# One maximum instruction over even and unpaired scores, and 64x64 matmul tiles for the scores with 144 added adjacency columns

## What was changed

The single keys' maximum goes away. Even and single scores lie side by side in two neighbouring banks (932 columns), and one instruction adds the differences to them and takes the maximum; the buffer of differences is 932 wide, zero behind the pairs, and that instruction writes its sums back to PSUM. All its scores are made behind its predecessor's end. Score matmuls and the adjacency's addition are split in two of 64 output rows, and the columns with added adjacency go from 120 to 144, GpSimd's from 722 to 698.

```diff
+DIFFW = N - PAIRS
-ADDED = 120
+ADDED = 144
-        diff = [sb(f"diff{b}", [P, LEAD_PAIRS]) for b in range(2)]
+        diff = [sb(f"diff{b}", [P, DIFFW]) for b in range(2)]
...
             n, a = pairs_of(m), t_ps if first and m % 2 else s_ps
-            return (a[:, 0, 0:n], a[:, 1, 0:n], a[:, 2, 0:N - 2 * n]), 2 if first or m == TILES + 1 else 1
+            rest = a[:, 1:3, :].rearrange("p b c -> p (b c)")
+            return (a[:, 0, 0:n], rest), 2 if first or m == TILES + 1 else 1
...
-            def single_maximum(h, s):
+            def key_maximum(h, s):
                 m = TURN[h, s]
-                dve.wait_ge(singles_ready, m + 1)
-                nc.vector.reduce_max(part_max[h % 2][:, s, 1:2], max_ps(m)[0][2], AX_X).then_inc(singles_maxed, 1)
-
-            def pair_maximum(h, s):
-                m = TURN[h, s]
-                dve.wait_ge(evens_ready, m + 1)
+                dve.wait_ge(rest_ready, m + 1)
                 dve.wait_ge(relu_ready, m + 1)
-                d = diff[m % 2][:, 0:pairs_of(m)]
-                nc.vector.tensor_tensor_reduce(out=d, in0=max_ps(m)[0][1], in1=d, scale=1.0, scalar=LOWEST, op0=ALU.add, op1=ALU.max,
-                                               accum_out=part_max[h % 2][:, s, 0:1]).then_inc(pairs_maxed, 1)
+                dve.wait_ge(tail_zeroed, 2 + min(2, max(0, m + 1 - len(FIRST_MAXIMA))))
+                rest = max_ps(m)[0][1][:, 0:N - pairs_of(m)]
+                nc.vector.tensor_tensor_reduce(out=rest, in0=rest, in1=diff[m % 2][:, 0:N - pairs_of(m)], scale=1.0, scalar=LOWEST, op0=ALU.add, op1=ALU.max,
+                                               accum_out=part_max[h % 2][:, s:s + 1]).then_inc(keys_maxed, 1)
...
-                    if ahead:
-                        single_maximum(*ahead)
                     if pairs:
-                        pair_maximum(*pairs)
+                        key_maximum(*pairs)
...
+            def score(out, keys, moving):
+                for side in GROUPS:
+                    ins = mm(out[side:side + SCORE_ROWS, :], keys[:, side:side + SCORE_ROWS], moving, start=True, stop=True)
+                return ins
...
+            def rest_scores(h, s):
+                m = TURN[h, s]
+                (_, rest), ago = max_ps(m)
+                if m >= ago:
+                    pe.wait_ge(keys_maxed, m - ago + 1)
+                n = pairs_of(m)
+                cut = 2 * n + BANK - n
+                g = GROUPS[0]
+                score(rest[:, BANK:N - n], max_queries(h, s, g), k_ops[h % 3][g:g + MAX_ROWS, cut:N])
+                g = GROUPS[1]
+                ins = score(rest[:, 0:n], max_queries(h, s, g), k_ops[h % 3][g:g + MAX_ROWS, 0:2 * n:2])
+                if n < BANK:
+                    ins = score(rest[:, n:BANK], max_queries(h, s, g), k_ops[h % 3][g:g + MAX_ROWS, 2 * n:cut])
+                ins.then_inc(rest_ready, 1)
...
-                g = GROUPS[c == 1 or c == 2 and quiet]
-                rows = slice(g, g + SCORE_ROWS)
-                ins = mm(bank[:, 0:w], k_ops[h % 3][rows, t::TILES], q_ops[h % 3][rows, c0:c0 + w], start=True, stop=c != 1)
+                for side in GROUPS:
+                    g = (GROUPS[1] - side, side, GROUPS[1])[c]
+                    rows = slice(g, g + SCORE_ROWS)
+                    ins = mm(bank[side:side + SCORE_ROWS, 0:w], k_ops[h % 3][rows, t::TILES][:, side:side + SCORE_ROWS], q_ops[h % 3][rows, c0:c0 + w],
+                             start=True, stop=c != 1)
...
-                    ins = mm(t_ps[:, 1, ADDED_AT - c0:w], ident_half[0:ROWS, :], adj_halves[0:ROWS, t, part * ADDED:(part + 1) * ADDED],
-                             start=False, stop=part == 1)
+                    for side in GROUPS:
+                        rows = slice(side, min(side + SCORE_ROWS, ROWS))
+                        ins = mm(t_ps[rows, 1, ADDED_AT - c0:w], ident_half[rows, rows], adj_halves[rows, t, part * ADDED:(part + 1) * ADDED],
+                                 start=False, stop=part == 1)
...
                     if ahead:
                         diff_scores(*ahead)
-                        single_scores(*ahead)
                     shifted_third(h, i, 2)
                     if pairs:
-                        even_scores(*pairs)
+                        rest_scores(*pairs)
```

More of the change, by code:

```diff
@@ L265, in build_block @@
         v_sb = [sb(f"v_sb{b}", [P, TILES * VROW]) for b in range(2)]
-        part_max = [sb(f"part_max{b}", [P, TILES, 2]) for b in range(2)]
+        part_max = [sb(f"part_max{b}", [P, TILES]) for b in range(2)]
         neg_max = [sb(f"neg_max{b}", [P, TILES], F16) for b in range(2)]
@@ L312, in build_block @@
         neg_max_placed = [sem(f"neg_max_placed{b}") for b in range(2)]
-        diff_ready, relu_ready = sem("diff_ready"), sem("relu_ready")
-        singles_ready, singles_maxed = sem("singles_ready"), sem("singles_maxed")
-        evens_ready, pairs_maxed = sem("evens_ready"), sem("pairs_maxed")
+        diff_ready, relu_ready, tail_zeroed = sem("diff_ready"), sem("relu_ready"), sem("tail_zeroed")
+        rest_ready, keys_maxed = sem("rest_ready"), sem("keys_maxed")
         neg_max_ready = sem("neg_max_ready")
@@ L550, in _ @@
                 nc.gpsimd.memset(part, 0.0).then_inc(pads_set, 1)
+            for buf in diff:
+                nc.gpsimd.memset(buf[:, LEAD_PAIRS:DIFFW], 0.0).then_inc(tail_zeroed, 1)
             pool.wait_ge(xt_ready, 1)
@@ L606, in _, with zero_tail @@
                 tt(part, part, adj[A, t0:t1, N - EXTRA:N], ALU.mult).then_inc(extra_probs, 1)
+            def zero_tail(m):
+                pool.wait_ge(keys_maxed, m + 1)
+                nc.gpsimd.memset(diff[m % 2][:, PAIRS:LEAD_PAIRS], 0.0).then_inc(tail_zeroed, 1)
+            zero_tail(len(FIRST_MAXIMA) - 2)
             for h in range(1, HEADS + 1):
                 for t in range(TILES):
+                    if (h, t) == (1, 1):
+                        zero_tail(len(FIRST_MAXIMA) - 1)
                     if t == V_TURN and h < HEADS:
@@ L750, in relu_diff @@
                 if m >= 2:
-                    act.wait_ge(pairs_maxed, m - 1)
+                    act.wait_ge(keys_maxed, m - 1)
                 nc.scalar.activation(diff[m % 2][:, 0:pairs_of(m)], max_ps(m)[0][0], ACT.Relu).then_inc(relu_ready, 1)
@@ L1044, in _, with negate_maxima @@
                         next_maximum()
-            def single_maximum(h, s):
+            def key_maximum(h, s):
                 m = TURN[h, s]
-                dve.wait_ge(singles_ready, m + 1)
-                nc.vector.reduce_max(part_max[h % 2][:, s, 1:2], max_ps(m)[0][2], AX_X).then_inc(singles_maxed, 1)
-            def pair_maximum(h, s):
-                m = TURN[h, s]
-                dve.wait_ge(evens_ready, m + 1)
-                dve.wait_ge(relu_ready, m + 1)
-                d = diff[m % 2][:, 0:pairs_of(m)]
-                nc.vector.tensor_tensor_reduce(out=d, in0=max_ps(m)[0][1], in1=d, scale=1.0, scalar=LOWEST, op0=ALU.add, op1=ALU.max,
-                                               accum_out=part_max[h % 2][:, s, 0:1]).then_inc(pairs_maxed, 1)
-            def join_parts(h):
+                dve.wait_ge(rest_ready, m + 1)
+                dve.wait_ge(relu_ready, m + 1)
+                dve.wait_ge(tail_zeroed, 2 + min(2, max(0, m + 1 - len(FIRST_MAXIMA))))
+                rest = max_ps(m)[0][1][:, 0:N - pairs_of(m)]
+                nc.vector.tensor_tensor_reduce(out=rest, in0=rest, in1=diff[m % 2][:, 0:N - pairs_of(m)], scale=1.0, scalar=LOWEST, op0=ALU.add, op1=ALU.max,
+                                               accum_out=part_max[h % 2][:, s:s + 1]).then_inc(keys_maxed, 1)
+            def negate_maxima(h):
                 b, n = h % 2, max_tiles(h)
-                dve.wait_ge(singles_maxed, TURN[h, n - 1] + 1)
-                dve.wait_ge(pairs_maxed, TURN[h, n - 1] + 1)
+                dve.wait_ge(keys_maxed, TURN[h, n - 1] + 1)
                 if h >= 2:
                     dve.wait_ge(neg_max_placed[b], placed_of(h - 2))
-                nc.vector.tensor_reduce(neg_max[b][:, 0:n], part_max[b][:, 0:n, :], AX_X, ALU.max, negate=True).then_inc(neg_max_ready, 1)
+                ts(neg_max[b][:, 0:n], part_max[b][:, 0:n], -1.0, None, ALU.mult).then_inc(neg_max_ready, 1)
             def side_product(h, t):
@@ L1121, in _ @@
             for u, (h, s) in enumerate(FIRST_MAXIMA[:1 + TILES]):
-                single_maximum(h, s)
-                pair_maximum(h, s)
+                key_maximum(h, s)
                 next_maximum()
@@ L1132, in _ @@
                 elif u == EXTRA_TURN:
-                    join_parts(0)
+                    negate_maxima(0)
                 elif u == 8:
@@ L1136, in _ @@
                     ts(neg_top[:], adj_ps[:, P:P + 1], 2.0, None, ALU.mult).then_inc(neg_top_ready, 1)
[L1137 to L1147, removed]
+            negate_maxima(1)
+            for h, s in FIRST_MAXIMA[1 + TILES:-1]:
+                key_maximum(h, s)
             dve.wait_ge(e_ready, TILES)
```

(31 more changed lines are left out.)

## The computation

```python
h = jnp.maximum(_layernorm(x), 0.0)
x = x + _L0_gnn_ref(h, adj, weight, bias)        # a graph layer, before the part changed here
h = jnp.maximum(_layernorm(x), 0.0)
q = (h @ Wq.T).reshape(d, n, 8); k = ...; v = ... # d = 128 slices, n = 1354 nodes, width 8
a = jnp.einsum('dnh,dmh->dnm', q, k) * d ** -0.5
a = a + adj + adj
a = softmax(a, axis=2)
out = jnp.einsum('dnm,dmh->dnh', a, v).reshape(n, 1024) @ Wo.T
x = x + out
```

## Baseline

| | before |
|---|---|
| time, median of 3 runs | 401.99 us (401.95 to 402.05) |
| the profiled execution's span | 399.9 us (cores 399.4 to 399.9) |
| TensorE matmuls busy | 389.7 us (97%), 3203 instructions |
| TensorE weight loads busy | 160.0 us (40%), 3203 instructions |
| VectorE busy | 378.3 us (95%), 937 instructions |
| ScalarE busy | 367.3 us (92%), 636 instructions |
| GpSimd busy | 333.9 us (83%), 276 instructions |

### One profiled run, no edit

The page is one execution under the profiler, slowest core; times in us unless marked ns, Lnnn a source line. Parts: engine busy times, 40 slices in busy tenths (PEclk is TensorE's granted clock), DMA queues, the critical chain, the costliest instruction groups (busy, mean ns, idle before and its releaser), DMA issues. The chain is left out here.

```text
span 399.9 us, 9439 instructions; the slowest of 8 cores (399.4 to 399.9 us)
## 1 busy us (share of the span) xinstructions
PE 389.7 (97%) x3203; PEld 160.0 (40%) x3203; DVE 378.3 (95%) x937; ACT 367.3 (92%) x636; POOL 333.9 (83%) x276
## 2 busy tenths in 40 slices
PE   7999989999999999999999999999999999999997
PEld 3665924443333333333333333333333333333344
DVE  8797999899999999999999999999999999999783
ACT  6868897799999999999999999999999999998881
POOL 4021465699999999999999999999999999999991
PEclk9899999999999999999999999999999999999999
DMA  6999447401010101010101010101010101010100
GB/s 183 262 350 314 132 87 153 99 19 37 16 39 11 40 13 39 11 40 12 39 12 40 13 39 13 40 11 40 13 40 11 40 12 40 17 42 12 32 2 10
DMA packets 25469, 23.76 MB, mean 59 GB/s; under 512 B 18735, under 2 KB 21977, under 8 KB 24910
## 3 DMA queue, kind: packets, MB, share of 16 engines
q1 hardware_dynamic: 25422, 23.16, 22.3%
HBM read 19.55 MB, written 3.51 MB: 58 GB/s over the span
## 5 line engine op out<-in xcount | busy, mean ns | idle before, releaser
L613 POOL TENSOR_TENSOR ring<-ring,adj_sb 124x722 f32<-124x722 f32 x176 | 302.5, 1737 | 7.9 <-ACT ring L809 2.1
L809 ACT ACTIVATE ring<-t_ps 124x842 f32<-124x842 f32 (+1 forms) x176 | 146.6, 833 | 0.2 <-issue 0.2
L1372 PE MATMUL o_ps<-ring,v_sb 124*9 124x339 f32 (+4 forms) x1408 | 133.1, 450 | 1.1 <-DVE o_sb L1088 0.7
L1051 DVE TENSOR_REDUCE part_max<-s_ps 128x1 f32<-128x510 f32 (+1 forms) x171 | 114.2, 668 | 1.1 <-PE s_ps L1316 0.6
L1060 DVE CUSTOM_DVE_ANT_0 diff<-s_ps,diff 128x422 f32<-128x422 f32 (+1 forms) x171 | 101.3, 592 | 1.1 <-ACT diff L753 0.6
L1344 PE MATMUL t_ps<-q_ops,k_ops 64*128 64x512 f16 (+1 forms) x440 | 101.1, 380 | 0.5 <-ACT ring L809 0.2
L753 ACT ACTIVATE diff<-s_ps 128x422 f32<-128x422 f32 (+1 forms) x171 | 90.2, 528 | 6.6 <-PE s_ps L1307 2.6
L1316 PE MATMUL s_ps<-k_ops,q_ops 63*128 63x510 f16 (+1 forms) x171 | 71.9, 420 | 0.0
L1307 PE MATMUL s_ps<-pair_ops,q_ops 63*128 63x422 f16 (+1 forms) x171 | 66.6, 390 | 0.2 <-ACT diff L753 0.2
L1325 PE MATMUL s_ps<-k_ops,q_ops 63*128 63x422 f16 (+1 forms) x171 | 62.1, 363 | 0.8 <-DVE part_max L1060 0.6
L1081 DVE TENSOR_TENSOR ring<-t_ps,adj_sb 124x512 f32<-124x512 f32 x88 | 60.2, 684 | 1.9 <-ACT t_ps L814 1.9
(11 more groups left out here) (212 smaller groups left out, 353.8 us busy)
## 6 DMA issues: line engine op xcount, KB each, us to landing
adj_sb<-in_adj_t SPq DMA_DIRECT2D x2, 2708.0 KB, 22.8
k_ops<-k_split SPq DMA_DIRECT2D x68, 42.3 KB, 2.0
q_ops<-q_split SPq DMA_DIRECT2D x32, 84.6 KB, 2.5
adj_sb<-in_adj_t SPq DMA_DIRECT2D x1, 2031.0 KB, 33.2
ring<-in_wqk SPq DMA_DIRECT2D x1, 1024.0 KB, 18.4
ring<-in_adj_mine SPq DMA_DIRECT2D x1, 1001.0 KB, 12.4
v_sb<-v_rows SPq DMA_DIRECT2D x17, 47.6 KB
o_cols<-o_sb SPq DMA_DIRECT2D x45, 11.9 KB
```

The lines of the kernel that those rows point to most:

```text
L613: tt(probs[t][A, cols], probs[t][A, cols], adj[A, t, cols], ALU.mult).then_inc(pool_probs, 1)
L809: nc.scalar.activation(probs[i][A, first:EDGES[2]], pair_ps[A, first:EDGES[2]], ACT.Exp, scale=SCALE).then_inc(exp_done, 1)
L1051: nc.vector.reduce_max(part_max[h % 2][:, s, 1:2], max_ps(m)[0][2], AX_X).then_inc(singles_maxed, 1)
L1372: ins = mm(o_ps[32 * c:32 * c + VROW, at:at + w], v_sb[b][0:ROWS, t * VROW:(t + 1) * VROW], probs[t][0:ROWS, c0:c0 + w], start=t == 0, sto ...
```

## On the chip

The kernel now needs 2.8% more time.

The changed kernel takes 413.18 us (413.03 to 413.64) against 402.02 us in the same session, 1.0278 times as long (95% interval 1.0265 to 1.0291): 11.2 us slower.

What follows compares the result with a forecast made beforehand. The prediction took GpSimd's product to set the loop's turn most directly: 61 ns less a turn gave 10.8 us, ScalarE's floor capped it at 7.6. It took about 8 us off: 394 us, 8 times in 10 between 389 and 402.

Steps and rivals of the forecast that it cites:

- VectorE's term: Main loop: one 932-column instruction of 1118 ns replaces 679 and 587 ns ones; VectorE's turn falls from 1.753 to 1.68 us.
- The sum: Main loop: engines' work per turn compared; 7.6 to 10.8 us less expected, about 8 taken, giving 394 us.
- GpSimd's product as what sets the turn most directly: Main loop: 24 fewer columns at 2.55 ns each cut the turn by 61 ns, 10.8 us over 176 turns.
- A gain of 8 us: Whole kernel: about 8 us taken from an expected 7.6 to 10.8 us less, giving 394 us.
- ScalarE as a floor: Main loop: ScalarE's unchanged 1.74 us a turn, taken as a floor, caps the gain at 43 ns a turn, 7.6 us.
- TensorE was to gain room from the 64x64 tiles: Main loop: four 64x64 tiles can run together and the addition no longer takes the whole array; no time counted.
- The strongest way to the other side: Main loop: all 932 scores made between two maxima; VectorE's turn becomes 1.82 us, time near 415 us; slower, chance 0.16.

## Review

### Why the prediction was wrong

The prediction said 394 us (389 to 402), faster with a chance of 0.79; the kernel took 413.18 us, slower.

Main cause, shown: the one maximum reads all 932 scores from a single pair of banks, so the next tile's scores can be made only between two maxima. Maximum (1.19 us), signal (0.06), six matmuls (0.51) and signal (0.04) close a circle of 1.80 us, where VectorE's three instructions before took 1.71 us a plain turn. With half of the columns of TensorE's weighted sums left out, the time was 414.0 us against 413.2, and TensorE waited 0.43 us a turn for the maximum. With two alternating banks besides, it fell to 399.6 us and the plain turn to 1.65 us; that kernel made the same six matmuls and a maximum of the same length, but left the maxima of the single keys out and wrote the maximum's sums to SBUF. In the changed kernel with the maximum's sums sent to SBUF and nothing else different, the plain turn was 1.75 us and the time 408.6 us. Keeping two maximum instructions, with the small tiles and the 144 columns, took 401.9 us, as long as before the change.

Point by point:

- The step that failed is VectorE's term. The sum gave VectorE a turn of about 1.68 us from its own work and put its wait for the next scores at nothing. As its own work this held: the long instruction took 1134 ns where 1118 were estimated, and without the bank's wait the plain turn was 1.65 us. But the wait between two maxima was 0.61 us, and the maximum before it took 1.19 us to the end of its accumulator's read, so the plain turn was 1.80 us.
- The sum also took GpSimd's product as what sets the turn most directly, so that 61 ns less would shorten every turn. This step failed too. The product fell by 49 ns (1735 to 1686 ns), but with the two maxima kept that gave no time at all: GpSimd's idle time grew from 7.6 to 12.6 us in 280 us. The engine with the least idle time before, VectorE with 4.7 us, is the likelier limit: that kernel kept its three instructions, its plain turn of 1.71 us and the time. No run shortens VectorE's work alone.
- A gain of 8 us was not there even without the circle. The sum named ScalarE as a floor that caps the gain at 7.6 us and still took 8. The kernel without the circle and with TensorE relieved was only some 2.6 us faster than the one before.
- TensorE was to gain room from the 64x64 tiles. Not in this kernel. With matmuls of 128 output rows in their place, the one maximum and the 144 columns kept, it took 409.0 and 410.1 us; the six small matmuls of the circle took 0.51 us, three wide ones 0.45 us. The Trainium skill, "TensorEngine Tiling (Array Packing)", section "Restrictions", says that column tiling disables the fast weight load. The traces are in line with that: a load of 64x64 of the scores took 185 ns, one of 64x128 136 ns.
- The strongest way to the other side, as the prediction named it, was this circle, with a turn of 1.82 us and a time near 415 us. The mechanism came true; that the figures came so close is in part luck. It took 1.04 us for the maximum and 0.78 us for the wait, and 1.19 and 0.61 us were measured, so the two errors nearly cancel. One to two us of the time go with a lower clock on the slowest core, which the estimate did not hold. What was wrong was to give it a chance of 0.16. The sum compared each engine's work in a turn and never put the circle beside it: an estimate from the trace of the kernel before, of a maximum of 1118 ns, one matmul of 422 columns (359 ns) as the least that can follow, and two signals of some 0.05 us, already gives about 1.6 us, against 1.68 hoped for. With six matmuls in place of that one there was nothing to spare.

Not all of the 11.2 us is the circle. One to two us come from the start of the loop, where two cores lost clock and took 411.2 and 411.3 us against 409.1 to 410.1 on the others. The two lines are core 5 (span 411.3 us) and core 4 (409.1 us) of the changed kernel, 76 to 80 us; the columns are the stretch, its length, busy us (x instructions) of TensorE's matmuls, its loads, VectorE, ScalarE and GpSimd, then granted clock, DMA share and GB/s:

```profile
76.00:80.00 4.00, 3.82 (x32) 2.00 (x30) 1.42 (x3) 2.83 (x5) 2.41 (x4) 0.50 0.24 66
...
76.00:80.00 4.00, 3.53 (x47) 2.36 (x46) 2.64 (x4) 4.00 (x8) 3.37 (x6) 1.00 0.26 69
```

On core 5 the granted clock was 0.50, the lower level of 1.2 GHz, and the loop's first product started at 78.64 us; on core 4 it was 1.00 and the product started at 77.24 us. In the kernel before it started at 76.59 us on core 4. So on core 5 about 1.4 us of the start go with the lower clock, and its loop was 0.8 us longer than core 4's. On core 4 the change cost 9.2 us, 8.5 of them in the loop. Why the clock fell on cores 0 and 5 is not shown.

### What to carry to other kernels

When two instructions that read separate buffers are merged, the buffers are released together: add up reader, signal, writer, signal as one circle, and compare it with each engine's work in a turn before counting the fixed cost that the merge saves. An engine's busy share, and even a chain that puts 80% on it, does not make it the limit: here TensorE had both, and with half of its sums left out the time stayed where it was. Before an engine is relieved, look for the one with the least idle time: here 49 ns less of GpSimd's work a turn bought nothing while VectorE stayed all but full.

### What the runs showed of the hardware

- Reading the accumulator of VectorE's add-and-maximum instruction took 141 ns where that instruction wrote its 932 sums to PSUM, and 82 ns where it wrote its sums to SBUF (in the kernel before, and in the changed kernel with only that output moved). Moving the output alone took the plain turn from 1.80 to 1.75 us.
- Loads of 64x64 tiles of the scores took 182 to 190 ns each in the changed kernel, longer than the 132 to 150 ns of loads twice as wide in the kernel before, though they overlap: six start and end within 0.31 us. For the adjacency's addition the difference is smaller: 113 ns for 64x64, 97 ns for 124x128.
- In the kernel that put all six score matmuls of the maximum on the half of the array that also made 512 columns of the shifted scores, these ran one behind another, though the 512 go into another bank: with 512, 420, 422 and 90 columns on one half they needed 0.90 us in all.
